# A graph kernel's fused attention stage: another order of the work in pairs of visits, and gathered key rows for one pair of tiles

### What is the reference?

```python
# layer 0: attention over edges, then a feed-forward block
h = layernorm(triplet_h, ln_attn_g, ln_attn_b)
qkv = (h @ Wqkv + bqkv).reshape(n, 3, H, DH)          # 8 heads of 32
q, k, v = qkv[:, 0] * SCALE, qkv[:, 1], qkv[:, 2]
scores = jnp.einsum('ehd,ehd->eh', q[src], k[dst])
e = jnp.exp(scores - segment_max(scores, dst)[dst])
sa = e / segment_sum(e, dst)[dst]
x = triplet_h + segment_sum(v[src] * sa[:, :, None], dst)
y = layernorm(x, ln_res_g, ln_res_b)
return x + gelu(y @ W_in + b_in) @ W_out + b_out      # 256 -> 1024 -> 256

# layer 1: relational messages, 8 edge types
W = jnp.einsum('rb,bio->rio', comp, basis)
h_all = jnp.einsum('ni,rio->nro', node_feats, W)      # 3125 x 8 x 256
agg = segment_sum(h_all[src, edge_types], dst)
h = gelu(agg + node_feats @ loop_w + h_bias + node_feats)
return layernorm(h) * ln_gamma + ln_beta
```

### What was edited?

- The order of TensorE's, ScalarE's, VectorE's and GpSimd's lists in the fused stage is new. All four messages of a block stand in the even visit after its feed-forward layer, with the transpose that they need; before, two stood in the odd visit. The second product stands later in the odd visit, the hidden layer at the end of the even one.
- The exponentials of the odd visit's first two pairs stand ahead of the gelus on ScalarE, those of an even visit's first pair at the end of the odd visit.
- VectorE makes the attention's mean and first norm (`prepare`, `normalize`) two pairs later, the second norm's statistics at the last pair of the odd visit, and its scale (`scale_of`) at the first pair of the next even visit.
- The key rows of the second pair of each odd visit are not made by TensorE. GpSimd gathers them by destination, in fp32, from a new table `kf_tab` into `kg`. The first stage stores that table, 25 stores more, and a key buffer of four blocks is reused only once its stores are done.

The diff without the renamings, semaphore counts, declarations and the paths that this input does not take:

```diff
@@ -75,6 +75,7 @@
             basis, comp, loop_w, h_bias, gamma, beta, out):
 
     qv_tab = nc.dram_tensor("qv_tab", (NP, 2 * D), FP32).ap()
+    kf_tab = nc.dram_tensor("kf_tab", (NP, KW), FP32).ap()
     k_tab = nc.dram_tensor("k_tab", (NPAD, 3 * KW), BF16).ap()
     dst16 = nc.dram_tensor("dst16", (G, GE), I16).ap()
     bounds = nc.dram_tensor("bounds", (G, 2), FP32).ap()
...
@@ -253,6 +254,8 @@
                     j = b % NST
                     sp.wait_ge(qkv_taken, 2 * b + 1)
                     sp.dma_start(qv_tab[b * P:(b + 1) * P, :], qvst[:, j, :, :].rearrange("p c d -> p (c d)")).then_inc(stored[j], 16)
+                    sp.wait_ge(qkv_taken, 2 * b + 2)
+                    sp.dma_start(kf_tab[b * P:(b + 1) * P, :], kf[:, b % NK, :]).then_inc(stored[j], 16)
                     sp.wait_ge(kl_ready, b + 1)
                     sp.dma_start(k_tab[b * P:(b + 1) * P, :], kst[:, j, :, :].rearrange("p c d -> p (c d)")).then_inc(stored[j], 16)
                     if b == 1:
...
@@ -541,13 +545,14 @@
                     j = b % NST
                     dve.wait_ge(qkv_ready, b + 1)
                     if b >= NST:
-                        dve.wait_ge(stored[j], 32 * (b // NST))
+                        dve.wait_ge(stored[j], 48 * (b // NST))
                     if b >= NK:
+                        dve.wait_ge(stored[(b - NK) % NST], 48 * ((b - NK) // NST) + 48)
                         dve.wait_ge(r1_ready, b - NK + 1)
                         dve.wait_ge(sq_ready, 2 * (b - NK) + 2)
                     nc.vector.tensor_tensor(qvst[:, j, :, :], ps[:, 2 + b % 2, :].rearrange("p (c d) -> p c d", d=D), bq[:, 0::2, :],
                                             ALU.add).then_inc(qkv_taken, 1)
-                    nc.vector.tensor_tensor(kf[:, b % NK, :], ps[:, 4 + b % 2, 0:D], bq[:, 1, :], ALU.add).then_inc(qkv_taken, 1)
+                    nc.vector.tensor_tensor(kf[:, b % NK, 0:D], ps[:, 4 + b % 2, 0:D], bq[:, 1, :], ALU.add).then_inc(qkv_taken, 1)
 
                 def find_bounds():
                     dve.wait_ge(s_rows, 32)
...
@@ -766,6 +772,15 @@
 
             LASTV = G - 1
             LASTM = hid_of(LASTV)
+
+            def gathered(v, j):
+                return v % 2 == 1 and j == 1
+
+            def keys_before(v):
+                return sum(not gathered(a, j) for a in range(v) for j in range(PAIRS))
+
+            def keys_upto(v, j):
+                return keys_before(v) + sum(not gathered(v, i) for i in range(j + 1))
 
             def x_of(m):
                 return xs[:, m * D:(m + 1) * D]
...
@@ -1071,6 +1087,21 @@
                             out=rowbuf[:, u * T + t, 0:2 * D], out_offset=None, in_=qv_tab,
                             in_offset=bass.IndirectOffsetOnAxis(ap=srcs[:, v * T + t:v * T + t + 1], axis=0)
                         ).then_inc(row_in[u * PAIRS + t // 2], 16)
+                        if t % 2 and gathered(v, t // 2):
+                            gather_keys(v, t // 2)
+                        if t == 3 and v >= 1 and out_of(v - 1) is not None:
+                            residual(out_of(v - 1))
+                        if t == 5 and before(v):
+                            shift_result(before(v) - 1)
+
+                def gather_keys(v, j):
+                    if v >= 2:
+                        pool.wait_ge(k_used, PAIRS * (v - 2) + j + 1)
+                    for t in (2 * j, 2 * j + 1):
+                        pool.indirect_dma_start(
+                            out=kg[:, t % 2, :], out_offset=None, in_=kf_tab,
+                            in_offset=bass.IndirectOffsetOnAxis(ap=dsti[:, v * T + t:v * T + t + 1], axis=0)
+                        ).then_inc(kg_in, 16)
 
                 def residual(m):
                     if m == 0:
...
@@ -1086,11 +1117,6 @@
 
                 for v in range(G):
                     gather(v)
-                    if out_of(v) is not None:
-                        m = out_of(v)
-                        residual(m)
-                        if m >= 1:
-                            shift_result(m - 1)
                 for m in range(LASTM, NBLK):
                     residual(m)
                 for m in range(LASTM - 1, NBLK):
...
@@ -1171,33 +1197,38 @@
                     hid, out, old = hid_of(v), out_of(v), before(v)
                     if v == FIRST:
                         act.wait_ge(s_w2, 16 * 10)
-                    weights(v, 0)
+                    if v == 0:
+                        weights(0, 0)
+                    if old is not None:
+                        relu(old)
+                    if v >= 1:
+                        take(v - 1)
+                    if v % 2 == 0:
+                        if old is not None:
+                            h1_features(old)
+                        weights(v, 1)
                     if old is not None:
                         keep_messages(old, 0)
-                    if v >= 1:
-                        take(v - 1)
-                    weights(v, 1)
+                        keep_h1(old)
+                    weights(v, 2)
                     if old is not None:
                         keep_messages(old, 1)
+                    weights(v, 3)
+                    if old is not None:
                         keep_messages(old, 2)
-                    weights(v, 2)
+                    if v + 1 < G:
+                        indicators(v + 1)
                     if old is not None:
                         keep_messages(old, 3)
                     if hid is not None:
-                        weights(v, 3)
                         y_features(hid)
                     if v + 1 < G:
-                        indicators(v + 1)
-                    if out is not None:
-                        relu(out)
-                    if hid is None:
-                        weights(v, 3)
+                        weights(v + 1, 0)
+                        if v % 2 == 0:
+                            weights(v + 1, 1)
                     if hid is not None:
                         gelu(hid, 0)
                         gelu(hid, 1)
-                    if out is not None:
-                        h1_features(out)
-                        keep_h1(out)
                 take(LASTV)
                 relu(LASTM)
                 h1_features(LASTM)
...
@@ -1244,11 +1275,16 @@
                 def keys(v, j):
 
                     u = v % 2
+                    if gathered(v, j):
+                        return
                     if j == 0:
                         pe.wait_ge(indT_ready, v + 1)
                         pe.wait_ge(kwin_in[u], 16 * (v // 2) + 16)
-                    if PAIRS * v + j >= 2:
-                        pe.wait_ge(k_used, PAIRS * v + j - 1)
+                    last_user = PAIRS * v + j - 2
+                    if last_user >= 0 and gathered(last_user // PAIRS, last_user % PAIRS):
+                        last_user -= 2
+                    if last_user >= 0:
+                        pe.wait_ge(k_used, last_user + 1)
                     tiles = indT[:, u, :].rearrange("p (e t) -> p t e", t=T)
                     for t in (2 * j, 2 * j + 1):
                         for c in range(3):
...
@@ -1329,36 +1365,45 @@
                     hid, out, old = hid_of(v), out_of(v), before(v)
                     if v == FIRST:
                         pe.wait_ge(s_w2, 16 * 10)
-                    if out is not None:
-                        feed(out)
                     keys(v, 2)
+                    if v % 2:
+                        keys(v, 3)
+                        add_up(v, 0)
+                        if out is not None:
+                            feed(out)
+                        add_up(v, 1)
+                        keys(v + 1, 0)
+                        turn(v + 1)
+                        add_up(v, 2)
+                        keys(v + 1, 1)
+                        add_up(v, 3)
+                        continue
+                    if v >= 1:
+                        carry(v - 1)
                     if old is not None:
-                        message(old, 2)
+                        turn_h1(old)
+                        message(old, 0)
                     add_up(v, 0)
                     keys(v, 3)
                     if old is not None:
-                        message(old, 3)
+                        message(old, 1)
                     add_up(v, 1)
                     if v + 1 < G:
                         keys(v + 1, 0)
-                    if hid is not None:
-                        turn_y(hid)
+                    if old is not None:
+                        message(old, 2)
                     if v + 1 < G:
                         turn(v + 1)
                     add_up(v, 2)
+                    if old is not None:
+                        message(old, 3)
+                    if hid is not None:
+                        turn_y(hid)
+                    add_up(v, 3)
                     if hid is not None:
                         hidden(hid, 0)
```

(65 more changed lines are left out.)

### What does the profiler show before the change?

One profiled execution on the slowest core, in us unless ns is written; L12 is line 12 of the kernel. 1 busy time (PEld: TensorE's weight loads), 2 busy tenths in 40 slices (PEclk: granted clock), 3 DMA queues, 4 the chain that ended last, 5 costly groups with the idle time before them and its releaser, 6 DMA issues. The chain is left out here.

```text
span 1616.9 us, 18545 instructions
## 1 busy us (share of the span) xinstructions
PE 1165.0 (72%) x5460; PEld 866.4 (54%) x5460; DVE 909.2 (56%) x2797; ACT 452.6 (28%) x1150; POOL 885.0 (55%) x960
## 2 busy tenths in 40 slices
PE   5874579999899989998899988464554456445544
PEld 2442466677667766677667755243343344334433
DVE  5664567767777677767777661113434433433344
ACT  4652124444434434444444433000000000000000
POOL 2655555555555555555555410566666666666761
PEclk9997899999999999999999999577776777677767
DMA  6548666676666666665666611233333333443432
GB/s 203 144 137 268 205 195 193 195 235 196 211 202 213 212 206 196 193 224 184 202 191 220 194 44 57 80 108 106 117 113 112 115 114 109 120 117 108 119 109 61
DMA packets 137074, 255.69 MB, mean 158 GB/s; under 512 B 40426, under 2 KB 85460, under 8 KB 134026
## 3 DMA queue, kind: packets, MB, share of 16 engines
q0 software_dynamic: 50176, 154.19, 32.0%
q1 hardware_dynamic: 85834, 99.10, 19.1%
q10 hardware_dynamic: 960, 1.18, 0.2%
HBM read 192.76 MB, written 61.63 MB: 157 GB/s over the span
## 5 line engine op out<-in xcount | busy, mean ns | idle before, releaser
L1070 POOL DMA_INDIRECT arena<-qv_tab,srcs x392 | 385.4, 983 | 343.5 <-PE ps L1266 252.3
L1664 POOL DMA_INDIRECT arena<-h_all,typs x392 | 375.4, 958 | 215.2 <-issue 137.1
L1728 PE MATMUL ps<-arena 128*128 128x256 f32 x784 | 249.0, 480 | 76.6 <-DMA arena<-h_all,typs 43.1
L1266 PE MATMUL ps<-arena 128*128 128x264 f32 x784 | 221.4, 406 | 88.0 <-DVE arena L1414 49.3
L1728 PEld LDWEIGHTS ps<-arena 128*128 128x128 f32 x784 | 187.9, 247 | 134.4 <-DVE arena L1772 34.2
L1266 PEld LDWEIGHTS ps<-arena 128*128 128x128 f32 x784 | 140.0, 194 | 138.1 <-DVE arena L1414 65.2
L1477 DVE TENSOR_TENSOR arena<-arena,ps 128x512 f32<-128x512 f32 x196 | 134.1, 684 | 115.5 <-PE ps L1255 90.8
L1321 PE MATMUL ps<-wrel,arena 128*128 128x512 f32 x400 | 189.2, 599 | 1.7 <-ACT arena L1159 1.7
L1255 PE MATMUL ps<-arena 128*128 128x264 bf16 x1176 | 170.4, 283 | 18.6 <-DMA arena<-k_tab 16.8
L1255 PEld LDWEIGHTS ps<-arena 128*128 128x128 bf16 x1176 | 145.2, 145 | 48.4 <-DVE arena L1398 17.1
L1781 DVE TENSOR_TENSOR arena<-ps,rowb 128x256 f32<-128x256 f32 x25 | 10.6, 424 | 275.3 <-remote 245.0
(11 more groups left out here) (155 smaller groups left out, 1523.0 us busy)
## 6 DMA issues: line engine op xcount, KB each, us to landing
h_all<-arena SPq DMA_DIRECT2D x23, 1024.0 KB
arena<-dst SPq DMA_DIRECT2D x49, 256.0 KB
rel<-arena SPq DMA_DIRECT2D x77, 128.0 KB
arena<-k_tab SPq DMA_DIRECT2D x49, 198.0 KB
att<-arena SPq DMA_DIRECT2D x52, 132.0 KB, 5.7
qv_tab<-arena SPq DMA_DIRECT2D x25, 256.0 KB, 3.1
arena<-qv_tab,srcs POOLq DMA_INDIRECT x392
arena<-h_all,typs POOLq DMA_INDIRECT x392
```

Of the source, the lines that this page charges most:

```text
L1070: pool.indirect_dma_start(out=rowbuf[:, u * T + t, 0:2 * D], out_offset=None, in_=qv_tab, in_offset=bass.IndirectOffsetOnAxis(ap=srcs[:, v ...
L1266: last = nc.tensor.matmul(ps[:, AGG, 0:AW], ind[:, v % 2, t, :], rowbuf[:, v % 2 * T + t, D:2 * D + H], start=(t == 0), stop=(v == 0 and t ...
L1664: pool.indirect_dma_start(out=rowbuf[:, u * T + t, :], out_offset=None, in_=h_all[0:N * R, :], in_offset=bass.IndirectOffsetOnAxis(ap=typs ...
L1728: last = nc.tensor.matmul(ps[:, 6 + u, 0:D], ind[:, u, t, :], rowbuf[:, u * T + t, :], start=(t == 0), stop=(v == 0 and t == T - 1))
```

### How long did it take before?

| | us |
|---|---|
| median of 3 runs | 1619.19 (1611.39 to 1619.95) |
| the profiled execution | 1618.68, its span 1616.9 |

### What did the forecast say?

TensorE was taken to bound the fused stage. A net gain of 1.3 us in each of 22 pairs, 29 us, and 2 us lost in the first stage gave 1619 - 29 + 2 = 1592 us, between 1568 and 1611.

### Did it help?

New time over old: 1.0624, so slower.

The changed kernel takes 1719.07 us (median of 10 runs, 1715.39 to 1727.3) against 1619.62 us; the ratio is 1.0624, 95% interval 1.0595 to 1.0653. The profiled execution took 1723.37 us, its span is 1721.6 us.

The account below looks back on a forecast made before the run.

Parts of the forecast that it names:

- GpSimd gets two more gathers a pair, under its idle time: Fused stage: GpSimd, busy 196.9 of 360 us, takes two more gathers per pair of visits; no cost was entered.
- 2.2 us a pair of visits for the wait ahead of the messages: Even visit: messages wait behind norm scale, relu, transpose and copy; with a shorter wait before the hidden layer, 2.2 us a pair.
- the 3.5 us of expected gain: Fused stage, per pair of visits: at most 3.5 us from most of TensorE's 2.7 us wait and 0.84 us of key matmuls.
- What was expected to go: TensorE's idle time ahead of the attention sums, 2.7 us a pair, mostly removed; six key matmuls, 0.84 us, also off TensorE.
- 2 us were allowed for the stores of the key table: First stage: 25 more stores and a tighter buffer, allowed 2 us by guess.
- The strongest way to a slower kernel: Chain from norm scale to messages stalls TensorE 4 us a pair, not 2.2; first stage loses 5 us: about 1635 us.
- The 25.0 us of waits ahead of the sums: Fused stage: one of TensorE's two waits ahead of the attention sums, 25.0 and 16.6 us in about 15 pairs.

### Why was the prediction wrong?

It said 1592 us, between 1568 and 1611; the change made the kernel slower, 1719 us.

- **The main cause: GpSimd's indirect DMAs come in one unbroken row in the changed kernel, and in such a row TensorE's completions reach the other engines late.** In the changed kernel eight are issued back to back around the start of each even visit. TensorE's carry (the sums that a finished window of nodes hands to the next) and its transpose of h1 (the normed features that the messages need) were recorded as ended by 626.9 and 627.7 us in one pair of visits, and ScalarE, which copies both, could go on only at 630.6 and 632.0. With three short additions between GpSimd's issues, which nobody reads, and all else the same, the kernel took 1644.5 instead of 1719 us, and these two came on time. With one wait that makes a row of eight in the old kernel, and no work added, that kernel went from 1619.9 to 1702.5 us.
- **The step that failed: GpSimd's part was put at nothing, because GpSimd had idle time ("GpSimd gets two more gathers a pair, under its idle time").** GpSimd's share of busy time did stay low (195 of 360 us). But not the share mattered, the spacing did, and no term stood for what the new order does to it. In the old order the last three sums of an odd visit, which free the row buffers, ended over 6.2 us, and the gathers came in twos and fours. The new order puts them within 4.1 us, the gathers they free follow in one row of six, and the two key gathers make it eight. The new order alone, with no key gather, took 1705.7 us; the gathers alone, in the old order, 1627.7 us. So most of the loss comes with the order.
- **The term that was far too small: 2.2 us a pair of visits for the wait ahead of the messages** (scale of the second norm, relu, transpose, copy) and a shorter one ahead of the hidden layer. The chain itself cost less: with GpSimd's rows broken up TensorE stood 0.42 + 0.47 us in it. In the changed kernel TensorE stood 5.1 us ahead of the first message, and then ran at half clock for about 5 us, which by an estimate from the 3.78 and 1.88 us of equal messages costs 2.5 us. Against the 3.5 us of expected gain, 5.1 + 2.5 us leave 4.1 of the 4.7 us by which two visits grew (32.92 to 37.66 us); 4.7 us in 22 pairs is 104 us, and the fused stage grew by 101.
- **What was expected to go did go.** TensorE's waits ahead of the sums fell from 88.0 to 34.3 us over the kernel, and its busy time for key rows from 170.4 to 146.7 us. A gain of this kind is worth nothing while a wait elsewhere in the same pair takes its place.
- **The first stage** ended 2.9 us later, where 2 us were allowed for the stores of the key table. That the stores cost this is not shown: by the first gather, the six kernels with these stores ended the stage at 141.4 to 144.7 us, the two without at 141.8 and 143.1.
- **"The strongest way to a slower kernel"**, 1635 us, named the right place (the wait ahead of the messages) and 4 us a pair, but by a wrong mechanism, the length of the chain. With twelve unread matmuls in that wait the kernel took 1753.9 us and the completions stayed late; with GpSimd held silent there the chain had no wait beyond 0.5 us, and the late completions came in the row of ten issues that followed (1700.4 us).
- **A sign was in the profile before.** The turned indicators (the 0/1 matrices that TensorE transposes), recorded as ended at 605.25 us, reached ScalarE at 606.51, just when GpSimd's pair of issues ended. And in the last stage of the old kernel, where GpSimd issues sixteen and more in a row, completions were 7 us late in the median. The 25.0 us of waits ahead of the sums were not of this kind: they are fifteen of some 1.7 us, and that at 606.91 us ends with VectorE's weighing (606.85), which was late by VectorE's own list: it weighs a pair only behind the next pair's first product, and began that at 604.85, although the key rows for it had ended at 601.91, because it made the norm's scale first (602.87 to 604.77).

Open: by what path GpSimd's issues hold TensorE up, whether the issues themselves do it or the transfers that they start, and whether TensorE's work is late or only its notice; no run tells. The additions slow the issues down as well as parting them. No kernel with the new order is free of late completions in the fused stage (the one with the additions still has a row of six in each pair, 2.85 us late), so what the new order is worth without them was not measured.

### What carries over to other kernels?

Look at when a DMA-issuing engine issues, not only at how much of its time is free: an order that bunches the events that free buffers also bunches the gathers behind them. Where a consumer's wait ends at a "remote" or unnamed releaser some microseconds after the matmul's recorded end, lay GpSimd's timeline beside it before blaming the chain. Indirect DMAs in twos with something short between them cost this kernel far less than the same ones in one row (1644.5 against 1719 us).

### What was not expected of the hardware?

- In rows of two indirect issues TensorE's completions came 0.01 us after the recorded end, in rows of six 2.0 to 3.9 us, in rows of eight 3.9 to 5.5 us, in rows of sixteen 7.3 us (medians of the kernels that had them). In the two rows looked at for this, the first completions were on time and later ones were not. A break of about 0.7 to 0.9 us with a 128-column addition in it was enough to end a row; a pause of 0.66 us without one left the turned indicators 1.2 us late.
- VectorE's and ScalarE's own completions did not come late in the stretches shown: the copy of the window, 630.59 + 0.39, is followed by its semaphore at 630.99.
- Twelve more matmuls in the wait did not keep the clock up: TensorE still stood 4.20 us behind them, and the clock fell to 1.2 GHz in each pair of visits. And the clock is not needed for the loss: with a row of eight in the old kernel it stayed at 0.99 in the fused stage, and the kernel still took 83 us more.
